# A chunked scan: the state laid on the two partition halves, its addition moved behind the decayed C, and two unread products a slot

## What was changed

The state is held as 128 partitions x 128 columns: the even heads' 64 states on partitions 0 to 63, the odd heads' on 64 to 127, in place of 256 columns on all partitions with zeros in the half not used. The zeros beside B, their memset and B's second copy go. The old state's share of the output is made by four products of 64 x 64 weights instead of two of 128 x 128. VectorE adds the state of chunk q in slot q, behind the decayed C and one more step, in place of the start of slot q+1, and the mask comes first in a slot. The copy of C to both partition halves (`double_columns`) is issued one slot earlier. Before the output products of every slot TensorE makes two products, identity by triangle, into the PSUM place that the next products overwrite; nobody reads them.

```diff
@@ -879,7 +879,8 @@
         upto = k.sb("upto", [P, P])
         dt = k.sb("dt", [P, NT, HM])
         cum = k.sb("cum", [P, NT * HM])
-        decay = k.sb("decay", [P, 2, NT, HM])
+        decay = k.sb("decay", [P, NT, HM])
+        whole = k.sb("whole", [P, NT, 2])
         crow = k.sb("crow", [P, CROW_RING, HM * P])
         erow = k.sb("erow", [P, EROW_RING, 2, P])
         HALO = TAPS - 1
@@ -890,7 +891,7 @@
         xs = k.sb("xs", [P, 2, 2, BLK])
         bc = k.sb("bc", [P, 2, BLK])
         cc = k.sb("cc", [P, 2, BLK])
-        hs = k.sb("hs", [P, 2, DI])
+        hs = k.sb("hs", [P, 2, 2 * PM])
         ps_r = k.ps("r", [P, 2, BLK])
         names = ("raw_ps raw_ready conv_done tanh_done xs_ready exp_done g_ps x_ps "
                  "gap_ready gm_ready mx_ready cd_ready xrow_ready xdt_ready xdec_ready y_ps st_ps hd_ready hs_ready "
@@ -1193,9 +1194,13 @@
                         act.dma_start(cum_d[v, :, :].rearrange("(s r) l -> r s l", s=2), cumt[:, v, :, :]
                                       ).then_inc((cum_out, exp_out)[v], 16)
                     act.wait_ge(sums_ps, 3)
-                    for i in range(2):
-                        nc.scalar.activation(decay[:, i, :, :], sums_at(1 + i)
-                                             .rearrange("p (t h) -> p t h", h=HM), ACT.Exp).then_inc(exps, 1)
+                    nc.scalar.activation(decay[:, :, :], sums_at(1).rearrange("p (t h) -> p t h", h=HM),
+                                         ACT.Exp).then_inc(exps, 1)
+                    for half in range(2):
+                        rows = slice(half * S, (half + 1) * S)
+                        nc.scalar.activation(whole[rows, :, :], sums_at(2)[rows, :]
+                                             .rearrange("p (t j k) -> p t j k", j=2, k=2)[:, :, :, half],
+                                             ACT.Exp).then_inc(exps, 1)
                     for g in range(1, G):
                         tanh(act, 0, g)
 
@@ -1335,10 +1340,10 @@
             gm = s.sb("gm", [P, 2, P])
             mx = s.sb("mx", [P, 2, HM, P])
             cd = s.sb("cd", [P, 2, 2, P])
-            xrow = s.sb("xrow", [P, 2, DI + 3 * S])
+            xrow = s.sb("xrow", [P, 2, DI + S])
             xdt = s.sb("xdt", [P, 2, DI])
             xdec = s.sb("xdec", [P, 2, DI])
-            hd = s.sb("hd", [P, DI])
+            hd = s.sb("hd", [P, 2 * PM])
             zt = s.sb("zt", [P, BLK])
             zs = s.sb("zs", [P, 2, BLK])
             y = s.sb("y", [P, 2, 2, BLK])
@@ -1356,9 +1361,8 @@
             def heads(v):
                 return v.rearrange("p (h d) -> p h d", h=HM)
 
-            def b_places(q):
-
-                return xrow[:, q % 2, DI:].rearrange("p (k s) -> p k s", k=3)[:, 0::2, :]
+            def by_pair(v):
+                return v.rearrange("p (j d) -> p j d", j=2)
 
             def place(q):
 
@@ -1384,7 +1388,7 @@
                     for i in range(2, NT):
                         load_gaps(sp, i)
                         load_decays(sp, i)
-                        if i % TB == 1 and i > TB:
+                        if i % TB == 0:
                             double_columns(sp, i // TB)
 
                 @block.gpsimd
@@ -1403,16 +1407,15 @@
                                                 ALU.mult).then_inc(sem["xdt_ready"], 1)
                         pool.wait_ge(sem["xdt_ready"], i + 1)
                         nc.gpsimd.tensor_tensor(heads(xdec[:, p, :]), heads(xdt[:, p, :]),
-                                                per_head(decay[:, 0, i, :]), ALU.mult).then_inc(sem["xdec_ready"], 1)
-
-                    nc.gpsimd.memset(xrow[:, :, DI + S:DI + 2 * S], 0.0).then_inc(sem["cleared"], 1)
+                                                per_head(decay[:, i, :]), ALU.mult).then_inc(sem["xdec_ready"], 1)
+
                     scale_rows(0)
                     for q in range(NT - 1):
 
                         if q > 0:
                             pool.wait_ge(sem["hs_ready"], q)
-                        nc.gpsimd.tensor_tensor(heads(hd[:, :]), heads(hs[:, q % 2, :]), per_head(decay[:, 1, q, :]),
-                                                ALU.mult).then_inc(sem["hd_ready"], 1)
+                        nc.gpsimd.tensor_tensor(by_pair(hd[:, :]), by_pair(hs[:, q % 2, :]),
+                                                whole[:, q, :].unsqueeze(2).to_broadcast([P, 2, PM]), ALU.mult).then_inc(sem["hd_ready"], 1)
                         scale_rows(q + 1)
 
                 @block.scalar
@@ -1439,8 +1442,7 @@
                         if i >= 2:
 
                             act.wait_ge(sem["st_ps"], i - 1)
-                        nc.scalar.activation(xrow[:, i % 2, 0:DI], ps_a[:, 0:DI], ACT.Copy)
-                        nc.scalar.activation(b_places(i), ps_a[:, DI:DI + S].unsqueeze(1).to_broadcast([P, 2, S]),
+                        nc.scalar.activation(xrow[:, i % 2, :], ps_a[:, 0:DI + S],
                                              ACT.Copy).then_inc(sem["xrow_ready"], 1)
 
                     def take_gate(n, g):
@@ -1551,7 +1553,7 @@
                     def add_state(q):
                         dve.wait_ge(sem["st_ps"], q + 1)
                         dve.wait_ge(sem["hd_ready"], q + 1)
-                        nc.vector.tensor_tensor(hs[:, 1 - q % 2, :], hd[:, :], ps_v[:, STATE_AT:STATE_AT + DI],
+                        nc.vector.tensor_tensor(hs[:, 1 - q % 2, :], hd[:, :], ps_v[:, STATE_AT:STATE_AT + 2 * PM],
                                                 ALU.add).then_inc(sem["hs_ready"], 1)
 
                     def add_skip(m, g):
@@ -1589,17 +1591,12 @@
                         n, r, _ = place(q)
                         taps = [step for m, g in due(q, 1) for step in convolve(dve, m, g)]
 
-                        def tap():
-                            if taps:
-                                taps.pop(0)()
-
-                        if q > 0:
-                            add_state(q - 1)
+                        rest = taps + [lambda m=m, g=g: silu(dve, m, g)
+                                       for g, lag in SILU_LAG for m, f in due(q, lag) if f == g]
+                        if q + 1 < NT:
+                            mask_products(q + 1)
                         if n >= 1 and r >= 2:
                             apply_gate(n - 1, r - 2)
-                        tap()
-                        if q + 1 < NT:
-                            mask_products(q + 1)
                         for m, g in z_due(q - 1):
                             make_gate(m, g)
                         if q + 1 < NT:
@@ -1607,12 +1604,12 @@
                             decay_columns(q + 1)
                         if n >= 1 and r < 2:
                             add_skip(n - 1, r)
-                        while taps:
-                            tap()
-                        for g, lag in SILU_LAG:
-                            for m, f in due(q, lag):
-                                if f == g:
-                                    silu(dve, m, g)
+                        if rest:
+                            rest.pop(0)()
+                        if q + 1 < NT:
+                            add_state(q)
+                        for step in rest:
+                            step()
                     for g in range(2):
                         add_skip(NB - 1, g)
                         apply_gate(NB - 1, g)
@@ -1642,16 +1639,13 @@
                                          stop=True).then_inc(sem["g_ps"], 1)
 
                     def gather_state(q):
-                        if q == 0:
-                            pe.wait_ge(sem["cleared"], 3)
                         pe.wait_ge(sem["xdec_ready"], q + 1)
                         if q + 1 < NT:
                             pe.wait_ge(sem["gm_ready"], q + 2)
-                        by_pair = xdec[:, q % 2, :].rearrange("p (j k d) -> p j k d", j=2, k=2)
-                        to = ps_v[:, STATE_AT:STATE_AT + DI].rearrange("p (j k d) -> p j k d", j=2, k=2)
+                        rows = xdec[:, q % 2, :].rearrange("p (j k d) -> p j k d", j=2, k=2)
                         for k in range(2):
-                            op = nc.tensor.matmul(to[:, :, k, :], xrow[:, q % 2, DI + k * S:DI + k * S + P],
-                                                  by_pair[:, :, k, :], start=True, stop=True)
+                            op = nc.tensor.matmul(ps_v[k * S:(k + 1) * S, STATE_AT:STATE_AT + 2 * PM],
+                                                  xrow[:, q % 2, DI:DI + S], rows[:, :, k, :], start=True, stop=True)
                         op.then_inc(sem["st_ps"], 1)
 
                     def turn_columns(i):
@@ -1674,6 +1668,10 @@
 
                             pe.wait_ge(sem["skipped"], 2 * (n - 1))
 
+                        for pair in range(2):
+
+                            nc.tensor.matmul(ps_y[:, n % 2, pair, cols], ident[:, :], upto[:, :], start=True, stop=True,
```

(8 more changed lines are left out.)

## The program it belongs to

```python
A_cum = jnp.cumsum(dA, axis=-1)
Lmat = jnp.exp(segsum(dA))
xdt = xh * dtc[..., None]
Y_diag = jnp.einsum('bcln,bcsn,bhcls,bcshp->bclhp', Cc, Bc, Lmat, xdt)
decay_states = jnp.exp(A_cum[..., -1:] - A_cum)
states = jnp.einsum('bcln,bhcl,bclhp->bchpn', Bc, decay_states, xdt)
chunk_decay = jnp.exp(A_cum[..., -1])
def step(h, inp):
    s, d = inp
    return (h * d[..., None, None] + s, h)
# prevs: the state before each chunk, by a scan of step
Y_off = jnp.einsum('bcln,bchpn,bhcl->bclhp', Cc, prevs, jnp.exp(A_cum))
Y = (Y_diag + Y_off + xh * D[:, None]).reshape(Bsz, L, D_INNER)
```

## The kernel as it stood

| what | value |
|---|---|
| time, median of 3 runs | 2348.66 us (2338.86 to 2354.49) |
| time of the profiled execution | 2340.63 us |
| its span on the slowest core | 2338.9 us |
| TensorE busy | 2093.1 us (89%) |
| VectorE busy | 2088.0 us (89%) |
| ScalarE busy | 1865.4 us (80%) |
| GpSimd busy | 239.4 us (10%) |

### Profiler output for the unedited kernel

One profiled execution on the slowest core, in us unless ns is written; L12 is line 12 of the kernel. 1 busy time (PEld: TensorE's weight loads), 2 busy tenths in 40 slices (PEclk: granted clock), 3 DMA queues, 4 the chain that ended last, 5 costly groups with the idle time before them and its releaser, 6 DMA issues. The chain is left out here.

```text
span 2338.9 us, 64792 instructions; the slowest of 8 cores (2322.1 to 2338.9 us)
## 1 busy us (share of the span) xinstructions
PE 2093.1 (89%) x27857; PEld 1864.3 (80%) x27857; DVE 2088.0 (89%) x3021; ACT 1865.4 (80%) x2506; POOL 239.4 (10%) x280
## 2 busy tenths in 40 slices
PE   4099999999999999999999999993778999979999
PEld 4099999999999999999999999993646666644465
DVE  6899999999999999999999999996878888875266
ACT  4399999999999999999999999982667777742122
POOL 0000000100010010001001000100334444410000
PEclk8599999999999999999999999996579989889999
DMA  8676665665755656656666566304122322249500
GB/s 257 180 184 174 205 200 195 207 185 199 212 180 202 210 184 206 199 200 187 202 206 194 188 212 200 109 2 136 46 75 83 82 77 83 83 157 315 189 5 5
DMA packets 156633, 375.03 MB, mean 160 GB/s; under 512 B 16741, under 2 KB 60517, under 8 KB 155066
## 3 DMA queue, kind: packets, MB, share of 16 engines
q1 hardware_dynamic: 152922, 369.10, 51.1%
q10 hardware_dynamic: 3424, 1.79, 0.5%
HBM read 361.52 MB, written 5.11 MB: 157 GB/s over the span
## 5 line engine op out<-in xcount | busy, mean ns | idle before, releaser
L697 ACT ACTIVATE att_side<-gat_left,gat_right 128x1024 fp8e4<-128x1024 f32 x1320 | 1385.8, 1137 | 40.8 <-DVE att_sel L791 39.7
L811 PE MATMUL att_ps_v<-gat_vals,att_sel 128*128 128x132 f16 x16384 | 1134.4, 221 | 105.5 <-DVE att_sel L791 92.2
L811 PEld LDWEIGHTS att_ps_v<-gat_vals,att_sel 128*128 128x128 fp8e4 x16384 | 1000.0, 97 | 117.2 <-DVE att_sel L791 104.1
L819 PE MATMUL att_ps_v<-gat_vals,gat_mask 128*128 128x132 f16 x8192 | 697.0, 220 | 0.0
L791 DVE TENSOR_TENSOR att_sel<-att_side,gat_mask 128x1024 uint32<-128x1024 uint32 x512 | 627.0, 1228 | 12.8 <-issue 3.3
L819 PEld LDWEIGHTS att_ps_v<-gat_vals,gat_mask 128*128 128x128 fp8e4 x8192 | 536.3, 96 | 0.0
L775 DVE TENSOR_SCALAR att_side<-gat_left,att_neg_right 128x1024 uint8<-128x1024 f32 x728 | 524.7, 755 | 0.0
L150 DVE TENSOR_SCALAR gat_mask<-gat_adjr 128x2048 uint8<-128x2048 f32 (+1 forms) x273 | 317.7, 1164 | 23.1 <-DMA gat_adjr<-in_adj_w_dram 14.5
L141 POOL TENSOR_TENSOR gat_adjr<-gat_adjr,gat_ident 128x128 f32<-128x128 f32 x64 | 57.7, 906 | 1433.8 <-DMA gat_adjr<-in_adj_w_dram 1433.6
L1007 DVE SCALAR_TENSOR_TENSOR ssm_cv<-ssm_raw,ssm_cw,ssm_cv 128x512 f32<-128x512 f32 x144 | 120.2, 836 | 3.9 <-ACT ssm_raw L994 1.5
L1947 ACT ACTIVATE gnn_th<-gnn_ps_h 128x512 f32<-128x512 f32 (+1 forms) x48 | 28.6, 596 | 96.9 <-PE gnn_ps_h L2152 94.2
(11 more groups left out here) (296 smaller groups left out, 2069.0 us busy)
## 6 DMA issues: line engine op xcount, KB each, us to landing
gat_adjr<-in_adj_w_dram SPq DMA_DIRECT2D x512, 512.0 KB, 5.1
gnn_adjr<-in_adj_own_dram SPq DMA_DIRECT2D x16, 2048.0 KB, 14.8
ssm_crow<-cum_d SPq DMA_DIRECT2D x64, 256.0 KB, 3.4
gat_left<-left_t SPq DMA_DIRECT2D x120, 128.0 KB, 6.2
ssm_erow<-cum_d SPq DMA_DIRECT2D x128, 64.0 KB, 2.6
gat_mask<-in_x_dram SPq DMA_DIRECT2D x4, 1024.0 KB, 11.6
att_d<-att_att SPq DMA_DIRECT2D x8, 512.0 KB, 5.8
rows_xr<-in_x_dram SPq DMA_DIRECT2D x4, 1024.0 KB, 12.1
```

Source lines behind the costliest of these rows:

```text
L697: op = nc.scalar.activation(side[:, step % SIDE_RING, hh, j % ST, :], left[:, run % 2, hh, :], ACT.Sigmoid, bias=right[:, t, h:h + 1], sca ...
L811: nc.tensor.matmul(ps[:, b, hh * HC:(hh + 1) * HC], sel[:, step % SEL_RING, hh, i, b * P:(b + 1) * P].bitcast(F8), vals[:, k * ST + i, pai ...
L819: return nc.tensor.matmul(ps[:, b, 0:COLS].rearrange("p (h x) -> p h x", h=HP)[:, :, HC // 2:HC], masks.place(mask, w * NT + t).squeeze(1) ...
```

## Timing with the edit

The edit cost 0.62% of the run time.

The changed kernel took 2363.43 us, the median of 15 runs, against 2349.24 us for the kernel before in 15 runs. The ratio is 1.0062 with a 95% interval of 1.0043 to 1.0080, so it is slower by 0.6%, about 15 us. Some executions of every kernel fall into a slower state, in which the cores of one die show a lower clock: the medians hold them, the ratios and their intervals leave them out. The profiled execution took 2358.08 us, with a span of 2356.3 us on its slowest core, core 7. All of it lies in the scan. From the first to the last start of GpSimd's row scaling the scan takes 359.9 us on the mean of eight cores before and 373.3 us after.

A forecast was written before the change was run, and what follows sets the result against it. Neither TensorE nor VectorE was taken to have room in the scan, so their waits across its 64 slots bounded the gain. -13.6 - 8 - 8 - 5 + 5 gave about -30 us, taken as 28: 2320 us, range 2296 to 2346 us.

The forecast's parts named there:

- Both engines lack room in the scan: Scan, 1920 to 1960 us: TensorE busy 36.63 of 40 us at clock 0.91, VectorE 35.99; only waits can be won.
- The copy of C one slot earlier: Scan: issuing the copy of C to both halves earlier returns nearly all of TensorE's 13.6 us wait for it.
- The narrower state addition: VectorE in the scan: adding the state as 128x128 takes 290 ns against 417 ns, saving 8 us over 63 slots.
- Two or three conv steps between the addition and the next mask: VectorE in the scan: these steps shorten its 26.7 us wait for the group product by 8 us more.
- GpSimd's state decay has half the elements: Scan: the smaller GpSimd pass, 58.5 us before, slows VectorE less beside it, an estimated gain of 5 us.
- ScalarE's copy is off the path: Scan: ScalarE's copy gets shorter, but lies off the path; no gain was counted.
- The two products cost 51.8 us of TensorE: Scan: half lies in waits, much of the rest returns through side-by-side state products and a clock rising from 0.91 towards 1.0.
- VectorE's wait for the state product: Scan: this wait of VectorE, 15.1 us before, grows by about 5 us.
- The way to the other side: Scan: TensorE sets the slot, extra products hide in nothing; 51.8 us come on top of a 30 us gain, about 2370 us.

## Afterwards

### Why the prediction was wrong

The forecast was 2320 us, with a range of 2296 to 2346 us, a chance of 0.57 for faster by over 1% and of 0.35 for within 1%; the measured time was 2363.43 us, slower by 0.6%.

**The step that failed.** The forecast took the new order of VectorE's steps, the state's addition in the middle of a slot and the mask first in the next, for a gain of 8 us. It cost about 27 us: with the old order and all the rest of the change the kernel took 2333.33 us (ratio 0.9945 against 1.0062). The other terms came out so: the new layout of the state and the earlier copy of C gained about 14 us and not 27, and the two unread products, put at nothing on balance, were level in the new order as in the old. Together that is -14 + 27 = 13 us, near the 14 to 15 us that were measured.

**The main cause.** The new order of VectorE's steps makes TensorE stand about 1.0 us once in each block of four slots. VectorE waits for TensorE's gathered state, adds it, and only then makes the last silu of the block (the last step of its convolution), which TensorE needs right behind the gathering. Then VectorE has the mask as its first step and stands itself, 2.7 us in the turn of a block that was followed and 3.3 us at the longest, until TensorE has come from that silu to the group product, and so it is late for the next block. Behind such a standstill TensorE's granted clock falls from 1.00 to 0.50 for 3 to 7 us. With one gate and one step put ahead of the mask, so that two steps in place of one stand ahead of the state's addition (in the slot that ends a block, both silus), the kernel took 2329.43 us in place of 2363.43 (ratios to the kernel before 0.9911 and 1.0062). Its scan went from 373.3 to 340.9 us, TensorE's wait for the silu from 11.1 to 1.1 us of a stretch of 280 us, and the mean clock there from 0.926 to 0.994. With both silus ahead of the addition and the mask still first it took 2364.59 us, and with the mask moved and one step ahead of the addition 2360.90 us, so either move alone gave nothing. What stays open is the share of the second step that the good order has ahead of the addition in the other three slots of a block. The new order did take away TensorE's wait for the state's addition, 21.8 us before and 0.7 us after on the slowest cores, which the prediction does not count; but the time rose all the same.

**How much is the clock.** TensorE's idle share of that stretch was 4.0%, so of the 373.3 us about 15 us were standstill. In the rest, 358 us, the clock was 0.926, which costs 358 x 0.074 = 27 us. After the two moves it is 2 us of each. The clock cost more than the standstills themselves. This is an estimate from means. On the slowest core each of the 11 standstills for the silu from 1760 to 2040 us, 0.99 to 1.15 us long, was followed within 3 us by a fall. But not every one is: after both moves one of 1.08 us was left on the slowest core, and no fall came in the 30 us behind it. With the mask alone moved back the waits for the silu were 11.5 us and the mean clock 0.958. The Trainium skill, page "TensorE: Matmul & The Clock Gate", section "HAM oscillation — how this bites in real kernels", describes a matmul loop with a wait in each round, behind which the clock falls again every time. The trace agrees in the rhythm: 12 falls in 280 us on the slowest core, about one for each block of 24 us. It differs in the length of the wait: that loop waits 3 to 5 us for a DMA, TensorE here 0.99 us for a silu, and the measurement decides.

Point by point, each step of the prediction in italics:

- *Both engines lack room in the scan.* Right for the kernel before. What the prediction did not ask is which engine's standstill hands itself on at the block's turn.
- *The copy of C one slot earlier gives back nearly all of 13.6 us.* The wait is gone from the trace. Together with the new layout, in the old order and without products, it gained about 14 us of time (2338.46 us, ratio 0.9940) and 19 us of scan. The prediction had 13.6 + 8 + 5 = 27 us for the two, about twice what came.
- *The narrower state addition saves 127 ns a slot.* 417 ns went to 285 ns, 8.3 us in 63 slots, as forecast. Whether any of it reaches the time of the changed kernel, where VectorE waits more for TensorE than before, is not shown.
- *Two or three conv steps between the addition and the next mask take 8 us off the wait for the group product.* This is the step that failed. That wait, for the product of B and C that the mask is put on, rose on the slowest cores from 26.7 to 50.9 us. The steps were counted as an average over slots; in the slot that ends a block only one silu is behind the addition, and TensorE needs exactly that one before it can begin the work that leads to the mask.
- *GpSimd's state decay has half the elements, and VectorE gains 5 us.* The mean of that pass fell only from 928 to 799 ns, 58.5 to 50.3 us. VectorE's decayed C fell from 760 to 533 ns, but not by the smaller pass: with the new layout and the old order it took 811 ns. Its time goes with whether it runs beside a pass of GpSimd. From 1720 to 2020 us on the slowest core before, 43 of these passes ran mostly beside one and took 0.83 us, and 9 beside none took 0.42 us; in the changed kernel it was 12 and 24. So the new order gave this, and VectorE spent it waiting.
- *ScalarE's copy is off the path.* Nothing in the runs speaks against it.
- *The two products cost 51.8 us of TensorE, nearly all of it hidden or given back, and the clock may rise.* In the changed kernel this came about: 2363 us with them, 2366 us without. But it depends on what else is there. They cost about 39 us in the kernel before (ratio 1.0165), nothing measurable with the new layout in the old order (0.9945 against 0.9940), and some 15 us where the two steps were moved (0.9911 against 0.9849). In none of these orders did they win time clear of the intervals. They broke even where the mean clock rose from 0.863 to 0.926 and from 0.959 to 0.998.
- *VectorE's wait for the state product grows by about 5 us.* It went from 15.1 to 21.0 us.
- *The way to the other side: TensorE alone sets the slot, and the products come on top, 2370 us.* The time came within 7 us of that, but by luck: taking the products out did not bring it down.

### What to carry to other kernels

When steps of one engine are put in a new order, follow the slot in which a block ends, not the mean slot: list for each step what the other engine can't begin without it, and put these steps ahead of any wait for that same engine. A wait that is the first step of a slot wants work of its own in front of it; here one gate and one step were enough, but only together with a second step, in the block's last slot the silu, ahead of the addition. Judge filler products by a run with and without them in the order of steps at hand, since the same two products moved the time by anything from nothing to 39 us.

### What the runs showed of the hardware

A standstill of TensorE of 0.99 us, with TensorE busy before and after it, was followed some 2 us later by a stretch at a clock of 0.50 of about 3 us, in which TensorE was busy all the time. The same came behind all 11 such standstills of the changed kernel in 280 us, with stretches of 3 to 7 us. In a kernel whose TensorE was busy 278.40 of 280 us, with one standstill of 1.08 us, there was no such stretch.

Two products a slot that nobody reads raised the mean clock from 0.863 to 0.926 in the new order and from 0.959 to 0.998 in the old one, from 0.962 to 0.994 with the two steps ahead of the addition, and did not raise it in the kernel before, 0.913 without and 0.906 with them, where TensorE went on standing for the late copy of C.

VectorE's decayed C, a 128x256 pass with two inputs in SBUF, took 0.83 us beside a pass of GpSimd and 0.42 us beside none.

Eight passes of 64 x 64 weights, on two parts of the array in turn, took 0.65 us from the first start to the last end at full clock, against 0.71 us for four passes of 128 x 128 before. The Trainium skill, page "TensorEngine Tiling (Array Packing)", section "Key Properties", says that such tiles load and multiply independently of each other. The trace agrees: twice the number of passes takes no longer.
